# Content rows fetched from ScalarE's queue, and two buffers for each half of the rotations

### What does this kernel compute?

```python
k_content = heads(kv_c @ W_kdec, HEAD_DIM)
q_content = heads(q_c @ W_qdec, HEAD_DIM)
k_rope = heads(x @ W_krope, ROPE_DIM)
q_rope = heads(q_c @ W_qrope, ROPE_DIM)
q_rope = _apply_rope(q_rope, cos, sin)
k_rope = _apply_rope(k_rope, cos, sin)
q = jnp.concatenate([q_content, q_rope], axis=-1)
k = jnp.concatenate([k_content, k_rope], axis=-1)
scores = jnp.einsum('bhqd,bhkd->bhqk', q, k) * scale
...
attn = jax.nn.softmax(scores, axis=-1)
out = jnp.einsum('bhqk,bhkd->bhqd', attn, v)
```

### What was edited?

Each rh and rl becomes a pair of buffers, chosen by the half of the heads, with a semaphore of its own for each. SyncE's fetch keeps the rotated rows alone, in the same order. The content rows of half 0 are fetched by ScalarE's queue behind the exponential of slot 4, those of half 1 behind that of slot 6; ScalarE waits there for the content stores and for the score matmuls that last read the stack.

```diff
-        rh = [sb(f"rh{i}", [128, 2 * T], F16) for i in range(2)]
-        rl = [sb(f"rl{i}", [128, 2 * T], F16) for i in range(2)]
+        rh = [[sb(f"rh{i}{j}", [128, 2 * T], F16) for j in range(2)] for i in range(2)]
+        rl = [[sb(f"rl{i}{j}", [128, 2 * T], F16) for j in range(2)] for i in range(2)]
...
-                        send(p, half, side, rh[side], 0, hi_out[side])
+                        send(p, half, side, rh[side][half], 0, hi_out[side][half])
...
-                        send(p, half, side, rl[side], 1, lo_out[side])
+                        send(p, half, side, rl[side][half], 1, lo_out[side][half])
...
-                        wait(sp, content_out, 32 * (b + 1))
-                        for side, dst, parts in ((0, ks[p], (0, 1, 0)), (1, qs[p], (0, 0, 1))):
-                            for i, part in enumerate(parts):
...
+                        def rotated(side, part):
+                            out_done = (hi_out, lo_out)[part][side][half]
+                            wait(sp, out_done, 16 * (b + 1))
...
+                        rotated(0, 0)
+                        rotated(0, 1)
+                        rotated(1, 0)
+                        rotated(1, 1)
...
-                        wait(pool, lo_out[side], 16 * (2 * b + half))
+                        wait(pool, lo_out[side][half], 16 * b)
...
-                        wait(act, hi_out[side], 16 * (2 * b + half))
+                        wait(act, hi_out[side][half], 16 * b)
...
+                    def fetch_content(b, p, half):
+                        heads = slice(8 * half, 8 * half + 8)
+                        wait(act, content_out, 32 * (b + 1))
+                        wait(act, st_done, 8 * (b - 2) + 4 * half + 4)
+                        if b == 0:
+                            act.wait_ge(filled, 2)
+                            act.wait_ge(filled_late, 2)
+                        for side, dst, parts in ((0, ks[p], (0, 1, 0)), (1, qs[p], (0, 0, 1))):
+                            for i, part in enumerate(parts):
+                                src = content_d[p, part].rearrange("p n -> (p n)").rearrange(
+                                        "(s e d n) -> s e d n", s=2, e=2, d=HD)[1 - side, half]
+                                act.dma_start(dst[96 + 8 * i:104 + 8 * i, heads, :].rearrange(
+                                                  "p h t -> p (h t)"),
+                                              src).then_inc(stack_in[half][p], 16)
...
                         exps(s)
+                        if s in (4, 6) and has[1]:
+                            fetch_content(k + 1, 1 - par, s // 6)
```

More of the change, by code:

```diff
@@ L253, in attention_and_dispatch @@
         rope_sum, rope_hi, rope_lo = sem("rope_sum"), sem("rope_hi"), sem("rope_lo")
-        hi_out, lo_out = [sem("hi_out0"), sem("hi_out1")], [sem("lo_out0"), sem("lo_out1")]
+        hi_out, lo_out = ([[sem(f"{n}_out{i}{j}") for j in range(2)] for i in range(2)]
+                          for n in ("hi", "lo"))
         stack_in = [[sem(f"stack_in{half}{i}") for i in range(2)] for half in range(2)]
@@ L397, in fetch @@
                         arrived = stack_in[half][p]
[L398 to L407, removed]
-                        wait(sp, content_out, 32 * (b + 1))
-                        for side, dst, parts in ((0, ks[p], (0, 1, 0)), (1, qs[p], (0, 0, 1))):
-                            for i, part in enumerate(parts):
-                                src = content_d[p, part].rearrange("p n -> (p n)").rearrange(
-                                        "(s e d n) -> s e d n", s=2, e=2, d=HD)[1 - side, half]
-                                sp.dma_start(dst[96 + 8 * i:104 + 8 * i, heads, :].rearrange(
-                                                 "p h t -> p (h t)"),
-                                             src).then_inc(arrived, 16)
+                        def rotated(side, part):
+                            out_done = (hi_out, lo_out)[part][side][half]
+                            wait(sp, out_done, 16 * (b + 1))
+                            dst = (ks[p], qs[p])[side]
+                            src = rope_at(p, side, part)[half]
+                            for r in ((0, 64), (32,), (0, 32), (64,))[2 * side + part]:
+                                sp.dma_start(dst[r:r + 32, heads, :].rearrange(
+                                                 "p h t -> p (h t)"),
+                                             src.rearrange("r g n -> r (g n)")
+                                             ).then_inc(arrived, 16)
+                        rotated(0, 0)
+                        rotated(0, 1)
+                        rotated(1, 0)
+                        rotated(1, 1)
                     if has[1]:
@@ L509, in rest @@
                         wait(pool, rope_hi, turn + 1)
-                        wait(pool, lo_out[side], 16 * (2 * b + half))
-                        pool.tensor_tensor(rl[side][:, :], rot[side][:, :], rh[side][:, :],
+                        wait(pool, lo_out[side][half], 16 * b)
+                        pool.tensor_tensor(rl[side][half][:, :], rot[side][:, :], rh[side][half][:, :],
                                            ALU.subtract).then_inc(rope_lo, 1)
@@ L621, in rotary_hi @@
                         wait(act, rope_sum, turn + 1)
-                        wait(act, hi_out[side], 16 * (2 * b + half))
-                        act.activation(rh[side][:, :], rot[side][:, :],
+                        wait(act, hi_out[side][half], 16 * b)
+                        act.activation(rh[side][half][:, :], rot[side][:, :],
                                        ACT.Copy).then_inc(rope_hi, 1)
+                    def fetch_content(b, p, half):
[12 more added lines that the diff above has]
+                                              src).then_inc(stack_in[half][p], 16)
                     def maxima_out(b, p, half):
```

### What did one profiled run look like?

How to read it: one execution, slowest core, us unless ns; L and a number is a source line. 1 busy time by engine, 2 the same in 40 slices (tenths; PEclk the granted TensorE clock), 3 DMA queues, 4 the chain that set the end, 5 groups by cost and what they waited for, 6 DMA issues and landing times. The chain is left out here.

```text
span 939.4 us, 17383 instructions
## 1 busy us (share of the span) xinstructions
PE 853.4 (91%) x6404; PEld 616.8 (66%) x6404; DVE 744.0 (79%) x1068; ACT 439.3 (47%) x891; POOL 415.5 (44%) x409
## 2 busy tenths in 40 slices
PE   3778889888888888888999999999999999999987
PEld 3666777777777777656566666666566766667753
DVE  6466777777777777555999999999967888988884
ACT  3434666656656566545333333333364444444420
POOL 4656777777777677623555544455510000000000
PEclk9779999999999999999999999999999999999999
DMA  6445444444444444430071000000000000000000
GB/s 164 125 128 170 137 139 142 140 137 141 139 142 139 137 137 138 139 101 1 1 197 32 1 1 1 0 1 1 1 1 1 1 12 12 12 11 1 12 11 23
DMA packets 50990, 66.46 MB, mean 71 GB/s; under 512 B 6745, under 2 KB 39865, under 8 KB 50777
## 3 DMA queue, kind: packets, MB, share of 16 engines
q1 hardware_dynamic: 50010, 65.08, 24.6%
q10 hardware_dynamic: 896, 0.26, 0.2%
HBM read 42.12 MB, written 23.07 MB: 69 GB/s over the span
## 5 line engine op out<-in xcount | busy, mean ns | idle before, releaser
L477 POOL TENSOR_TENSOR e<-e,rden_d 128x1024 f32<-128x1024 f32 x64 | 122.6, 1915 | 120.5 <-DVE rden_d L834 120.5
L616 ACT ACTIVATE pt<-score 128x768 f32<-128x768 f32 x128 | 103.4, 808 | 101.9 <-PE score L1165 91.0
L899 DVE TENSOR_REDUCE mx<-score 128x6 f16<-128x768 f32 x128 | 122.5, 957 | 22.3 <-PE score L1181 22.2
L916 DVE TENSOR_TENSOR prod<-sums,rope 128x512 f32<-128x512 f32 x128 | 87.8, 686 | 56.0 <-PE sums L1150 55.4
L1110 PE MATMUL sums<-e,xn 128*128 128x512 f32 x256 | 121.1, 594 | 1.1 <-DVE raw L870 0.8
L599 ACT ACTIVATE e<-score 128x1024 f32<-128x1024 f32 x64 | 65.5, 1023 | 100.2 <-PE score L1095 100.2
L511 POOL TENSOR_TENSOR rl<-rot,rh 128x512 f16<-128x512 f32 x64 | 74.2, 1159 | 75.1 <-DMA rope_d<-rl 72.6
L494 POOL TENSOR_SCALAR_AFFINE_SELECT pt<-pt 128x512 f32<-128x512 f32 x128 | 80.7, 636 | 45.5 <-ACT pt L616 45.4
L1165 PE MATMUL score<-qs,ks 128*128 128x128 f16 x768 | 65.5, 222 | 22.6 <-DMA qs<-mT 18.3
L839 DVE TENSOR_REDUCE md<-score 128x32 f32<-128x1024 f32 x64 | 78.2, 1222 | 6.0 <-PE score L1086 5.6
L503 POOL TENSOR_TENSOR rot<-prod 128x512 f32<-128x512 f32 x64 | 81.7, 1276 | 0.5 <-DVE prod L916 0.5
(11 more groups left out here) (228 smaller groups left out, 2061.0 us busy)
## 6 DMA issues: line engine op xcount, KB each, us to landing
ks<-rope_d SPq DMA_DIRECT2D x96, 128.0 KB
qs<-rope_d SPq DMA_DIRECT2D x96, 128.0 KB
rope_d<-rh SPq DMA_DIRECT2D x64, 128.0 KB
rope_d<-rl SPq DMA_DIRECT2D x64, 128.0 KB
ks<-content_d SPq DMA_DIRECT2D x96, 32.0 KB
qs<-content_d SPq DMA_DIRECT2D x96, 32.0 KB
content_d<-ch SPq DMA_DIRECT2D x16, 128.0 KB, 4.3
content_d<-cl SPq DMA_DIRECT2D x16, 128.0 KB, 6.0
```

The lines of the kernel that those rows point to most:

```text
L477: pool.tensor_tensor(w, w, rden_d[:, u % 2, :].unsqueeze(2) .broadcast_to([128, HALF_E, SLOTS]), ALU.mult).then_inc(scaled, 1)
L616: act.activation(pt[:, (u // 2) % 2, at:at + 2, :], score[:, 0:2, 0:384], ACT.Exp, scale=SCALE).then_inc(exp_done, 1)
L899: dve.tensor_reduce(mx[:, half, :, at:at + 3:2].rearrange("p b e -> p e b"), score[:, 2:4, 0:384].rearrange("p e (b t) -> p e b t", b=3), ...
L916: dve.tensor_tensor(prod[side][:, c % 2], proj_of(9 * b + m).rearrange("p (a t) -> p a t", a=2), rope[:, :, :], ALU.mult).then_inc(proj_re ...
```

### How long did it take before?

| what | value |
|---|---|
| median time of 3 runs | 936.66 us (935.01 to 938.88) |
| the profiled execution: time, span | 941.09 us, 939.4 us |
| granted TensorE clock, mean | 0.983 of full speed |
| PE busy | 853.4 us (91%) |
| DVE, ACT, POOL busy | 744.0, 439.3, 415.5 us |
| DMA, ks and qs from rope_d | 192 issues of 128 KB |
| DMA, ks and qs from content_d | 192 issues of 32 KB |
| SyncE's stores of ch in two steps that follow each other, start | 221.27 and 244.84 us |

### Did it help?

Run time went up by 1.3%.

The changed kernel took 947.75 us, the median of 4 runs (943.83 to 952.37), beside 935.84 us for the kernel before (933.57 to 938.88): a ratio of 1.0127, with a 95% interval of 1.0072 to 1.0182. It is slower by about 12 us.

The account below looks back on a forecast made before the run. PE works through most of a 23.5 us attention step, stopped briefly by row maxima and cf. ScalarE's net 0.8 us a step, counted as 0.5 over 16 steps, takes 8 us off 936.7: 929 us, between 908 and 956.

Parts of the forecast that it names:

- 4 us had been reckoned: ScalarE's content issues: 2 us after the exponential of slot 4 and 2 us after that of slot 6, some 0.8 us overlapping.
- ScalarE's wait for the store of rh: ScalarE stands 2.00 us at rh until SyncE's previous store lands, 27.9 us over 300 us; the second buffer removes it.
- TensorE's waits for cf and the row maxima: PE's stops in the attention part: about 1.3 us a step for the stored maxima, 1.0 us for cf.
- SyncE would be relieved: SyncE, without six content fetches a half, saves some 2 us a half and starts the next half's stores and fetches sooner.
- meets an idle stretch: In slot 4 the issues' delay, 1.2 us after overlap, is nearly free: the exponential of slot 6 waited 2.88 us.
- let the maxima land earlier: Row maxima may land earlier with less traffic ahead, 1.7 us a step; PE's new stop in slot 7 takes part back.
- the balance in slot 6: Values' latents and exponential of slot 7 delayed 1.2 us, against 2.0 us back at rh: net 0.8 us a step for ScalarE.
- the way to a slower kernel: Each ScalarE issue costs 0.63 us: 6.0 us a step beyond overlap against 3.7 us gained, about 974 us; slower at 0.33.

### Why was the prediction wrong?

The forecast was a gain of 8 us, to 929 us; the changed kernel took 947.75 us and the kernel before 935.84 us, a loss of 12 us. That time lies inside the range of 908 to 956 us, but the way was wrong. The main cause of the slower time is the place of the issues in ScalarE's program. The twelve issues of a step last 5.0 us there (mean of twelve steps; 4 us had been reckoned), in front of two small instructions whose results TensorE waits for: between 100 and 400 us of the trace it stood 21.7 us for kvn, behind the issues of slot 4, and 9.0 us for the values' latents, behind those of slot 6. With the same twelve issues moved to the end of slot 5 and to slots 1 and 2 the kernel took 923.11 us instead of 947.75 us. So the place costs 24.6 us, the lower clock behind some of the stops included; what the change gains otherwise, 13.9 us against 937.04 us for the kernel before in the same set of runs, is less than that. The second buffers were kept in that run, so how much of the 13.9 us is theirs and how much comes from freeing SyncE isn't shown.

Point by point. That ScalarE's wait for the store of rh and TensorE's waits for cf and the row maxima would go was right: 28.4 us of TensorE's waits between 100 and 400 us fell away. That SyncE would be relieved was right as well: its waits for its own landings fell from 86.9 to 39.6 us in the same stretch.

The step that failed is the sentence that in slot 4 the delay "meets an idle stretch" and is "nearly free". The idle stretch of 2.88 us was ScalarE's, in front of the exponential of slot 6. Between it and the issues stand xn (a normalisation), the exponential of slot 5 and kvn (a scaled copy), and TensorE needs kvn before it can make the scores for that exponential. What was free was therefore not the 2.88 us but TensorE's own stop in front of those scores, its wait for the row maxima that ScalarE stores, 1.3 us a step (15.9 us in 12 waits). In the means of twelve steps the issues put the exponential of slot 5 2.2 us later behind that of slot 4 (1.51 us before, 3.69 us after); 1.3 us of it came out of the next stretch (4.35 and 3.05 us), and 0.9 us a step was lost where nearly nothing had been expected. Nor does this idle time last through the change: the prediction itself let the maxima land earlier, and that takes it away. With half 0 alone moved out of slot 4 no wait for the stored maxima was left either, and exponential 4 to exponential 6 took 5.25 us, against 5.85 us before and 6.75 us after the change.

The second failed term is the balance in slot 6, 2.0 us gained at rh against 1.2 us lost, 0.8 us a step to the good. The delay was larger and the gain smaller: exponential 6 to exponential 7 grew by 1.6 us (1.80 to 3.43 us), and from there to the next cf it shrank by 1.4 us (4.73 to 3.36 us), so 0.3 us a step was lost. The rest of the step became 0.4 us shorter, and a step took 0.75 us more where 0.5 us less was expected. By the times this place is the dearer one: with the six issues of half 1 alone moved from slot 6 to slots 1 and 2 the kernel took 929.59 us, and with the six of half 0 alone moved out of slot 4 it took 934.76 us, 18.2 and 13.0 us less than the changed kernel. And taking the wait of rh away is worth nothing by itself: with the second buffers alone, and the content on SyncE's queue, the kernel took 938.97 us, no faster than before: TensorE then waited 21.2 us for the content rows that SyncE fetched last, and ran at 1.2 GHz for some 3 us at four of those stops. With the content on ScalarE's queue in slots 4 and 6 and single buffers it took 946.55 us, the changed kernel's own time, and no wait of rh was left: in that place the buffers were not needed.

The sentence on the way to a slower kernel named the right engine, and the wrong price: it put 0.63 us on each issue, 7.6 us a step, and 974 us on the kernel. Three issues of content lasted 0.96 to 2.56 us, and 5.0 us a step made 947.75 us.

TensorE's clock is a part of the loss that was left out. In steps of the changed kernel it falls behind the stop at kvn. Stretches of 1 us around the stop of 2.62 us that ended at 331.59 us (length, then the busy us and instructions of TensorE, its weight loads, VectorE, ScalarE and GpSimd, TensorE's granted clock, DMA share, GB/s):

```profile
330.00:331.00 1.00, 0.00 (x0) 0.00 (x0) 0.81 (x1) 1.00 (x3) 0.00 (x0) 1.00 0.35 126
331.00:332.00 1.00, 0.41 (x4) 0.41 (x5) 0.00 (x0) 1.00 (x4) 0.63 (x1) 1.00 0.20 78
332.00:333.00 1.00, 1.00 (x9) 0.91 (x8) 0.00 (x0) 0.05 (x1) 0.86 (x1) 0.64 0.04 15
333.00:334.00 1.00, 1.00 (x15) 0.77 (x17) 0.69 (x1) 0.33 (x1) 1.00 (x3) 0.50 0.19 44
...
336.00:337.00 1.00, 0.97 (x12) 0.77 (x9) 0.52 (x2) 0.96 (x3) 0.00 (x0) 1.00 0.71 194
```

A granted clock of 0.50 is the 1.2 GHz level. The trace after has four such stretches between 100 and 400 us, each behind a stop at kvn of 1.69 to 2.62 us, and that of before, whose stops there were at most 1.68 us, has none. The four steps with one lasted 25.5 us in the mean, the nine others from 67 us on 24.5 us. By that estimate they cost at most about 4 us in this trace, for the two longest stops lie in these steps as well. The length of the stop alone does not decide it: other stops for kvn, one of 2.07 us among them, had no such stretch behind them, and with half 0 alone moved there were stretches behind stops of 1.1 us. Which do is open. No run held the clock fixed, so its share of the 12 us is an estimate; it cannot be the whole, since the kernel with half 0 moved alone ran at mean clocks of 0.969 to 0.982 and took 934.76 us, and the changed kernel took 947.75 us at 0.971 to 0.981.

### What carries over to other kernels?

An issue of a transfer is work of the engine that makes it: put it where that engine stands idle in front of nothing that another engine waits for, by reading the timeline of the next two or three instructions behind the place, not the size of the nearest idle stretch. Idle time that the change is itself to take away can't pay for the issues too. When a wait for a buffer disappears with a second buffer and the time does not move, look at the queue that drains the buffer; its own waits tell whether it is full (it waits for its own landings) or has slack (it waits for its producers). A stop that is taken away may return at the next engine in part, so measure each place alone as well as both.

### What did the runs show that was not expected?

The length of an issue did not follow the bytes: with an eighth of the bytes six issues lasted 2.7 us in slot 4 and 2.2 us in slot 6, in the mean, and with all of them 2.8 and 2.2 us. After the change three issues lasted 0.97 to 2.56 us in slot 4 and 0.96 to 1.28 us in slot 6, and what makes the difference isn't settled; SyncE was often issuing in the same stretch. The Trainium skill, in "Perfetto Trace Analysis", section "DMA Instruction — HWDGE (DVE, Sync)", says that the block that generates descriptors is shared by two sequencers (its note leaves open which two engines issue) and that the profiled length of an issue holds the wait for the block's lock. The trace fits this in one stretch, where three issues took 1.96 us beside two whole issues of SyncE, and not in another, where three took 0.96 us beside one whole issue of SyncE and the start of the next; no run here settles it.
